# A linear-attention and gated-FFN layer on eight cores: the second phase's order on five engines is changed

## The chip, the cores and the metric

One Trainium2 chip, all 8 of its cores. Each core computes one of the eight batch entries on its own; nothing is exchanged between them. The metric is device time in microseconds (us) of the slowest core.

## The reference

```
x = layernorm(x + attn(x)); x = layernorm(x + ffn(x))       # x: 8 x 4096 x 1024, float32

attn:  q = softmax(x Wq, over the 1024 outputs)
       k = softmax(x Wk, over the 4096 positions);  v = x Wv
       ctx = k^T v / 8;   y = (q ctx / 1024) Wo + bo
ffn:   xr = mu_r x + (1 - mu_r) x_prev;  xk = mu_k x + (1 - mu_k) x_prev
       r = sigmoid(xr W_r);   out = r * (relu(xk W_k)^2 W_v)
```

`x_prev` is x one position earlier.

## The kernel before

The kernel is written in five programs, one for each engine, with semaphores between them; each engine does its instructions in the order written. A core's 4096 positions are cut in 8 windows of 512 (`NW`), a window in 4 tiles of 128 positions (`NT`).

**First phase** (to about 303 us). For each window and each eighth of the 1024 key columns, TensorE makes k (`k_step`), ScalarE its exponential, TensorE its transpose (`k_transpose`) and the product with x, G = k^T x (`g_step`), which VectorE adds up in `g_acc` with running maxima. P = Wv Wo is made on the way.

**Between the phases.** G is scaled by the inverse sums (`g_scale`, even eighths on ScalarE, odd ones on VectorE), transposed on TensorE (`g_transpose`), evicted (`gt_evict`, again even and odd), and M = G P is formed in 8 steps of two halves (`m_product`; `m_evict` by ScalarE and VectorE), so that attention is q M. In PSUM, eight banks are shared by all of this by hand.

**Second phase**, by windows w. *Queries* (`q_window`): four tiles of 32 matmuls (L440); VectorE takes the maximum (`q_max`, L805), ScalarE the exponential (`q_exp`, L640), TensorE transposes (L456), ScalarE evicts (`q_evict`, L648). The fourth tile's transpose comes later (`q_transpose(w, 3)`). *u tiles* (L481): q M in 8 tiles; VectorE scales, adds x + bo, writes `xw` and takes statistics (`u_tile`, L820). POOL raises the variance to the power -1/2 (`rstd1`, L291), VectorE normalises (`h_apply`, L846, four instructions): `xw` holds h. *Transposes of h* (L496): eight steps, evicted by ScalarE to four buffers `hr` (`h_evict`). *Mixes* (`mix`, L855, L861, L863): a subtraction and two operations form xr and xk. *kf* (`kf_window`, L510): eight groups of 8 matmuls in banks 0 and 1; ScalarE does the relu (L684), VectorE the square (`kf_square`, L870). *c tiles* (`c_tile`, L528 and L541): eight, each 8 matmuls for r and 8 for the output, in banks 4, 5 and 6, 7; ScalarE does tanh (`r_tanh`, L694). *z tiles* (`z_tile`): VectorE multiplies with PSUM (L879), updates `xw` (L884: both inputs, `th` and `xw`, lie in SBUF), takes statistics (L888). POOL makes scale and shift in three small operations (`rstd2`), ScalarE applies them (`out_apply`, L701), SyncE stores, and then loads x of window w+3 in the same buffer.

The windows are interleaved. In the loop over w each engine does this, and the order is that of the code:

- TensorE: kf(w), u tiles of w+1 (for w from 1 to 6), c tiles 0 and 1, transposes of h(w+1) 0 to 3, c tiles 2 to 7 with the other transposes between them, queries of w+2. Output half of c tile j waits for z tile j-2; kf(w) waits for all mixes of w.
- VectorE: squares, u tiles of w+1, z tile 0, `h_apply(w+1)`, z tile 1, mixes and z tiles in turn, q maxima of w+2 among the last mixes.
- ScalarE: relus (the fourth q evict among them), tanh and evictions, `out_apply(w, 0)` behind tanh 6, `q_window(w+2)`, `out_apply(w, 1)`.
- POOL: `rstd1(w+1)`, `rstd2(w, 0)`, the load of `xq` for w+3, `rstd2(w, 1)`, `add_bo(w+2)` (L287: four instructions that add bo to `xw`, both inputs in SBUF). `add_bo` of 0, 1 and 2 stand ahead of the loop.

Of the kernel before, what the change touches and what calls it, by code (L numbers as in the profile page):

```python
# [8 lines left out]
ALU = mybir.AluOpType  # L9
# [7 lines left out]
NW = N // T  # L17
# [4 lines left out]
EPS = 1e-5  # L22
# [4 lines left out]
def build_nc():  # L27
# [146 lines left out]
    htm = sem("htm"); htv = sem("htv"); hli = sem("hli"); vdd = sem("vdd"); mixc = sem("mixc")  # L174
    kfm = sem("kfm"); kfr = sem("kfr"); kas = sem("kas")
    rmm = sem("rmm"); thv = sem("thv"); owm = sem("owm"); zt = sem("zt"); zev = sem("zev")
    vb2 = sem("vb2"); va2 = sem("va2"); vv2 = sem("vv2")
    gp2 = sem("gp2"); gq2 = sem("gq2"); pw2 = sem("pw2"); oap = sem("oap")

    def xt_loaded(w):  # L180

# [39 lines left out]
    def gpsimd_program(e):  # L221
# [69 lines left out]
            e.tensor_tensor(rs1[:], ve1[:], mhalf[:], ALU.pow).then_inc(pw1, 1)  # L291

        def rstd2(w, half):
            a, b = 2 * half, 2 * half + 2
            n = 2 * w + half + 1
            mean = mv2[w % 2][:].rearrange("p (t s) -> p t s", s=2)[:, a:b, 0]
            e.wait_ge(vv2, n)
            e.tensor_tensor(rs2[w % 2][:, a:b], ve2[w % 2][:, a:b], mhalf[:, a:b],
                            ALU.pow).then_inc(gp2, 1)
            e.wait_ge(gp2, n)  # L300
            e.tensor_tensor(nmr2[w % 2][:, a:b], mean, rs2[w % 2][:, a:b], ALU.mult).then_inc(gq2, 1)
            e.wait_ge(gq2, n)
            e.tensor_scalar(nmr2[w % 2][:, a:b], nmr2[w % 2][:, a:b], -1.0, 0.0, ALU.mult,
                            ALU.add).then_inc(pw2, 1)

        load_xq(0)
        e.wait_ge(lsm, 48)
# [5 lines left out]
        add_bo(2)  # L313
        rstd1(1)
        for w in range(NW):
            if w >= 1 and w + 1 < NW:
                rstd1(w + 1)
            rstd2(w, 0)
            if w + 3 < NW:
                load_xq(w + 3)  # L320
            rstd2(w, 1)
            if w >= 1 and w + 2 < NW:
                add_bo(w + 2)


    def tensor_program(e):
# [55 lines left out]
        def g_transpose(c):  # L382
            if c % 2 == 0:
                e.wait_ge(gsa, c // 2 + 1)
            else:
                e.wait_ge(gsv, c // 2 + 1)
            if c < 2:
                e.wait_ge(tev, NS)
            elif c % 2 == 0:
                e.wait_ge(gta, c // 2)  # L390
            else:
                e.wait_ge(gtv, c // 2)
            for i in range(8):
                m = e.transpose(bank_bf(2 + c % 2)[:, i * 128:(i + 1) * 128],
                                gs[:, c * D + i * 128:c * D + (i + 1) * 128], id_b[:])
            m.then_inc(gtm, 1)

        def m_product(c):
            if c % 2 == 0:
                e.wait_ge(gta, c // 2 + 1)  # L400
            else:
                e.wait_ge(gtv, c // 2 + 1)
            for h in range(2):
                if c < 2:
                    e.wait_ge(gac, 2 * NS)
                elif h == 0:
                    e.wait_ge(mea, c - 1)
                else:
                    e.wait_ge(mev, c - 1)
                for i in range(8):  # L410
                    m = e.matmul(bank(4 + 2 * (c % 2) + h),  # L411
                                 gt[:, i * D + 128 * c:i * D + 128 * (c + 1)],
                                 p_sb[:, i * D + 512 * h:i * D + 512 * (h + 1)],
                                 start=(i == 0), stop=(i == 7))
                m.then_inc(mmm, 1)

        def q_tile(w, t):
            n = NT * w + t
            if t == 0:
                e.wait_ge(l_xq, 16 * (w + 1))  # L420
                if w == 0:
                    e.wait_ge(l_wq, 16)
                    e.wait_ge(gta, 4)
                    e.wait_ge(gtv, 4)
                else:
                    e.wait_ge(uev, 8 * w)
            elif t == 1:
                if w == 0:
                    e.wait_ge(mea, 7)
                    e.wait_ge(mev, 7)  # L430
                elif w == 1:
                    e.wait_ge(qex, NT)
                else:
                    e.wait_ge(thv, 8 * (w - 1))
            else:
                e.wait_ge(qex, n - 1)
            b = 2 + 2 * (t % 2)
            for i in range(8):
                for h in range(2):
                    m = e.matmul(bank(b + h), xq[:, i * T + 128 * t:i * T + 128 * (t + 1)],  # L440
                                 wq[:, i * D + 512 * h:i * D + 512 * (h + 1)],
                                 start=(i == 0), stop=(i == 7))
            m.then_inc(qmm, 1)

        def q_transpose(w, t):
            n = NT * w + t
            e.wait_ge(qex, n + 1)
            if t >= 2 or w == 1:
                e.wait_ge(qev, n - 1)
            elif w == 0:  # L450
                e.wait_ge(mea, 8)
                e.wait_ge(mev, 8)
            else:
                e.wait_ge(zt, 8 * (w - 1) - 1 + t)
# [14 lines left out]
        def u_tile(w, j):  # L469
            t, h = j // 2, j % 2  # L470
            if w == 0 and j == 0:
                e.wait_ge(mea, 8)
                e.wait_ge(mev, 8)
            if h == 0:
                e.wait_ge(qev, NT * w + t + 1)
            if j < 2:
                e.wait_ge(qex, NT * w + 3)
            else:
                e.wait_ge(uev, 8 * w + j - 1)
            for d in range(8):  # L480
# [65 lines left out]
        for s in range(NS + 2):  # L546
            if s == P_STEP:
                p_product()
            if s < NS:
                k_step(s)  # L550
            if 1 <= s <= NS:
                k_transpose(s - 1)
            if s >= 2:
                g_step(s - 2)
        g_transpose(0)
        for c in range(8):
            if c < 7:
                g_transpose(c + 1)
            m_product(c)
        q_window(0)  # L560
        q_transpose(0, 3)
        for j in range(8):
            u_tile(0, j)
        q_window(1)
# [25 lines left out]
    def scalar_program(e):  # L590
# [88 lines left out]
        def kf_relu(w, q_left):  # L679
            if w:  # L680
                e.wait_ge(owm, 8 * w)
            for m in range(8):
# [2 lines left out]
                             scale=1.0).then_inc(kfr, 1)  # L685
                if m == 2 and q_left is not None:
                    q_evict(q_left, 3)

        def r_tanh(w, j):
            n = 8 * w + j  # L690
# [19 lines left out]
                k_exp(s)  # L710
        e.wait_ge(siv, 1)
        e.wait_ge(kmm, NS)
        for c in (0, 2, 4, 6):
            g_scale(c)
        gt_evict(0)
        for c in range(8):
            if c in (1, 3, 5):
                gt_evict(c + 1)
            m_evict(c)
        q_window(0)  # L720
        q_evict(0, 3)
        q_window(1)
        for c in range(4):
            h_evict(0, c)
# [3 lines left out]
        for w in range(NW):  # L728
# [11 lines left out]
                    out_apply(w, 0)  # L740
            if w + 2 < NW:
                q_window(w + 2)
            out_apply(w, 1)


    def vector_program(e):
# [125 lines left out]
        def z_tile(w, j):  # L872
# [14 lines left out]
            e.wait_ge(zev, n + 1)  # L887
            e.bn_stats(bs2[:, 6 * j:6 * (j + 1)], xs).then_inc(vb2, 1)  # L888
            if h == 1:
                if j == 1 and w >= 2:  # L890
                    e.wait_ge(pw2, 2 * (w - 1))
                e.wait_ge(vb2, n + 1)
                e.bn_aggr(mv2[w % 2][:, 2 * t:2 * t + 2], bs2[:, 12 * t:12 * t + 12]).then_inc(va2, 1)
            if j in (3, 7):
                e.wait_ge(va2, NT * w + t + 1)
                var = mv2[w % 2][:].rearrange("p (t s) -> p t s", s=2)[:, t - 1:t + 1, 1]
                e.tensor_scalar(ve2[w % 2][:, t - 1:t + 1], var, EPS, None,
                                ALU.add).then_inc(vv2, 1)

        for s in range(NS + 2):  # L900
            if s < NS:
# [5 lines left out]
            if s == NS:  # L907
# [6 lines left out]
                e.wait_ge(kmm, NS)  # L914
                g_scale(1)
                g_scale(3)
        e.wait_ge(gac, 2 * NS)
        g_scale(5)
        g_scale(7)
        gt_evict(1)  # L920
        for c in range(8):
            if c in (2, 4, 6):
                gt_evict(c + 1)
            m_evict(c)
        e.memset(hl[1][:], 0.0).then_inc(hli, 1)
        for t in range(NT):
            q_max(0, t)
        q_sums(0)
        for j in range(8):
            u_tile(0, j)  # L930
# [11 lines left out]
        for w in range(NW):  # L942
            kf_square(w)
            if 1 <= w < NW - 1:
# [1 line left out]
                for j in range(8):  # L946
                    u_tile(w + 1, j)
                moments1(w + 1)
            z_tile(w, 0)
            if w + 1 < NW:  # L950
                h_apply(w + 1)
            z_tile(w, 1)
            if w + 1 == NW:
                for j in range(2, 8):
# [70 lines left out]
```

## Time and profile before

| | |
|---|---|
| median of 3 runs | 1038.8 us (1037.61 to 1110.73) |
| profiled execution | 1037.85 us, its span 1036.2 us on core 5; the cores' spans are 1028.8 to 1036.2 us |
| TensorE busy (matmul) | 921.6 us, 89% of the span |
| VectorE busy | 638.8 us, 62% |
| ScalarE busy | 348.1 us, 34% |
| POOL busy | 142.9 us, 14% |
| mean DMA rate | 72 GB/s |

The span runs from the first to the last instruction of the core that is shown. PE is TensorE, DVE is VectorE, ACT is ScalarE, POOL is GpSimd, SPq is SyncE's queue. L12 is line 12 of the kernel before. In a timeline, bracketed time is idle time of the engine ahead of the row, with what ended it. A row can merge several instructions (x4). The end of a matmul group overlaps the start of the next by some 0.15 us.

### The profile page before, as it was taken

How to read it: one execution, taken by the hardware profiler on the slowest of the kernel's cores; microseconds unless marked ns; L12 is line 12 of the kernel's file. 1: busy time of each engine (PE TensorE's matmuls, PEld its weight loads, DVE VectorE, ACT ScalarE, POOL GpSimd, SP SyncE). 2: the span in 40 equal slices, each digit the busy share in tenths (PEclk: the TensorE clock that was granted, in tenths of full speed). 3: DMA queues.
4: the chain of work that ended last, by engine and by line, in shares of the span. 5: the costliest groups of instructions: out<-in, count | busy, mean ns of one | idle time of the engine just before them, and what ended most of it. 6: DMA issues, size and time to landing. Idle time of an engine off the chain costs nothing.

```text
span 1036.2 us, 14326 instructions; the slowest of 8 cores (1028.8 to 1036.2 us)
## 1 busy us (share of the span) xinstructions
PE 921.6 (89%) x4672; PEld 444.0 (43%) x4672; DVE 638.8 (62%) x1018; ACT 348.1 (34%) x729; POOL 142.9 (14%) x138
## 2 busy tenths in 40 slices
PE   0699999999989996799999999899899899899696
PEld 0244444444434443244444444445445444344242
DVE  0256660666662268678389588578668668938834
ACT  0234443444442313134323513513514413242322
POOL 4010010000003123000000400400400311400100
PEclk9899999999999999999999999999999999999898
DMA  9939997698204312001601601411320240110202
GB/s 122 138 50 163 138 143 123 89 140 139 41 4 161 94 29 41 0 1 41 163 1 42 152 11 42 90 74 42 67 97 16 48 142 1 41 42 0 82 1 82
DMA packets 42888, 74.85 MB, mean 72 GB/s; under 512 B 3776, under 2 KB 24256, under 8 KB 42816
## 3 DMA queue, kind: packets, MB, share of 16 engines
q0 software_dynamic: 31376, 39.85, 26.5%
q1 hardware_dynamic: 11440, 34.09, 8.9%
q8 instruction: 39, 0.64, 0.3%
q14 instruction: 33, 0.27, 0.1%
HBM read 97.00 MB, written 16.78 MB: 110 GB/s over the span
## 4 chain that ended last, share of the span: by engine, by line
PE 62%; DVE 20%; issue 10%; DMA 3%; ACT 3%; POOL 1%; DVEq 1%; ACTq 0%; POOLq 0%
PE pd L362 11%; PE pd L336 10%; PE pd L510 10%; PE pd L481 9%; PE pd L440 6%; DVE xw L884 4%; DVE dd L855 4%; DVE th L879 3%; PE pd L528 3%; DMA xn<-x 3%; PE pd L541 3%; DVE xk L863 3%; PE pd L411 3%; PE pd L377 3%; DVE bs L888 2%
## 5 line engine op out<-in xcount | busy, mean ns | idle before, releaser
L336 PE MATMUL pd<-xt,wk_sb 128*128 128x512 bf16 x512 | 124.1, 387 | 27.2 <-DMA wk_sb<-wk 27.2
L510 PE MATMUL pd<-xk,wk_sb 128*128 128x512 bf16 x512 | 120.2, 396 | 26.2 <-DVE xk L863 13.6
L362 PE MATMUL pd<-xn,kn 128*128 128x512 bf16 x512 | 122.5, 383 | 6.5 <-DMA xn<-x 6.5
L528 PE MATMUL pd<-wr_sb,xr 128*128 128x512 bf16 x512 | 121.5, 380 | 0.0
L481 PE MATMUL pd<-m_sb,qT 128*128 128x512 bf16 x512 | 114.4, 382 | 7.9 <-DVE xw L820 7.9
L541 PE MATMUL pd<-wv_sb,ka 128*128 128x512 bf16 x512 | 120.9, 379 | 0.0
L440 PE MATMUL pd<-wq_sb,xq 128*128 128x512 bf16 x512 | 115.7, 382 | 1.0 <-DVE xw L820 1.0
L870 DVE TENSOR_TENSOR ka<-ka 128x512 bf16<-128x512 bf16 x64 | 46.9, 749 | 90.4 <-ACT ka L684 90.3
L694 ACT ACTIVATE th<-pd 128x512 f32<-128x512 f32 x64 | 38.2, 597 | 173.2 <-PE pd L528 173.2
L771 DVE SCALAR_TENSOR_TENSOR g_acc<-g_acc,al,pd 128x512 f32<-128x512 f32 x112 | 83.5, 747 | 14.5 <-PE pd L362 1.3
L510 PEld LDWEIGHTS pd<-xk,wk_sb 128*128 128x128 bf16 x512 | 50.9, 101 | 90.8 <-issue 37.9
L336 PEld LDWEIGHTS pd<-xt,wk_sb 128*128 128x128 bf16 x512 | 50.8, 99 | 89.9 <-issue 32.1
L754 DVE TENSOR_REDUCE nmt<-pd 128x1 f32<-128x512 f32 x56 | 38.7, 691 | 80.0 <-PE pd L336 80.0
L287 POOL TENSOR_TENSOR xw<-xw,bo_b 128x1024 f32<-128x1024 f32 x32 | 76.9, 2433 | 49.7 <-DMA xw<-x 49.7
L606 ACT ACTIVATE kn<-pd 128x512 bf16<-128x512 bf16 x64 | 38.2, 598 | 129.2 <-PE pd L347 129.2
L481 PEld LDWEIGHTS pd<-m_sb,qT 128*128 128x128 bf16 x512 | 49.9, 98 | 69.1 <-issue 11.6
L541 PEld LDWEIGHTS pd<-wv_sb,ka 128*128 128x128 bf16 x512 | 50.1, 98 | 60.5 <-issue 0.5
L640 ACT ACTIVATE qn<-pd,nmx 128x1024 bf16<-128x1024 f32 x32 | 35.7, 1114 | 117.3 <-DVE nmx L805 117.3
L440 PEld LDWEIGHTS pd<-wq_sb,xq 128*128 128x128 bf16 x512 | 49.8, 99 | 58.8 <-issue 3.1
L528 PEld LDWEIGHTS pd<-wr_sb,xr 128*128 128x128 bf16 x512 | 50.5, 99 | 53.1 <-issue 0.8
L362 PEld LDWEIGHTS pd<-xn,kn 128*128 128x128 bf16 x512 | 47.7, 98 | 53.2 <-issue 8.3
L820 DVE SCALAR_TENSOR_TENSOR xw<-pd,rq,xw 128x512 f32<-128x512 f32 x64 | 47.6, 744 | 30.3 <-PE pd L481 30.1
(77 smaller groups left out, 1033.6 us busy)
## 6 DMA issues: line engine op xcount, KB each, us to landing
xw<-x SPq DMA_DIRECT2D x32, 512.0 KB, 5.5
out<-xw SPq DMA_DIRECT2D x32, 512.0 KB, 2.9
xn<-x POOLq DMA_DIRECT2D x8, 1024.0 KB, 11.7
xq<-xT POOLq DMA_DIRECT2D x8, 1024.0 KB, 14.1
xt<-xT POOLq DMA_DIRECT2D x7, 1024.0 KB, 10.3
wk_sb<-wk POOLq DMA_DIRECT2D x4, 512.0 KB, 24.6
wavT_sb<-wavT POOLq DMA_DIRECT2D x1, 2048.0 KB, 23.2
wo_sb<-wo POOLq DMA_DIRECT2D x1, 2048.0 KB, 34.8
```

The lines of the kernel that those rows point to most:

```text
L287: e.tensor_tensor(xs, xs, bo_b[:], ALU.add).then_inc(bod, 1)
L336: m = e.matmul(bank(s % 2), wk[:, i * D + 128 * c:i * D + 128 * (c + 1)], xt[w % 2][:, i * T:(i + 1) * T], start=(i == 0), stop=(i == 7))
L362: m = e.matmul(bank(4 + 2 * (s % 2) + h), kn[s % 2][:, t * 128:(t + 1) * 128], xn[w % 2][:, t * D + 512 * h:t * D + 512 * (h + 1)], start= ...
L440: m = e.matmul(bank(b + h), xq[:, i * T + 128 * t:i * T + 128 * (t + 1)], wq[:, i * D + 512 * h:i * D + 512 * (h + 1)], start=(i == 0), st ...
L481: m = e.matmul(bank(2 + h), qT[:, d * T + 128 * t:d * T + 128 * (t + 1)], m_sb[:, d * D + 512 * h:d * D + 512 * (h + 1)], start=(d == 0), ...
L510: i = e.matmul(bank(m % 2), wk2[:, k * D + 128 * m:k * D + 128 * (m + 1)], xk[:, k * T:(k + 1) * T], start=(k == 0), stop=(k == 7))
L528: m = e.matmul(bank(4 + j % 2), xr[w % 2][:, k * T + 128 * t:k * T + 128 * (t + 1)], wr[:, k * D + 512 * h:k * D + 512 * (h + 1)], start=( ...
L541: m = e.matmul(bank(6 + j % 2), ka[:, k * T + 128 * t:k * T + 128 * (t + 1)], wv2[:, k * D + 512 * h:k * D + 512 * (h + 1)], start=(k == 0 ...
L771: e.scalar_tensor_tensor(g, g, al[w % 2][:, c:c + 1], b, ALU.mult, ALU.add).then_inc(gac, 1)
L820: e.scalar_tensor_tensor(xs, bank(2 + h), rq[w % 2][:, t:t + 1], xs, ALU.mult, ALU.add).then_inc(uev, 1)
L855: e.tensor_tensor(dd[c % 2][:], now, before, ALU.subtract).then_inc(vdd, 1)
L870: e.tensor_tensor(k, k, k, ALU.mult).then_inc(kas, 1)
```

## The change

- TensorE does the first query window after the last `g_step`, ahead of the transposes of G and of M; the transpose of query 3 stands behind G's second transpose. The waits on banks follow. ScalarE and VectorE take the first window's exponentials, evictions and maxima ahead of G's evictions, between their scalings of G.
- VectorE does `h_apply(w+1)` ahead of z tile (w, 0), not behind it.
- ScalarE does `out_apply(w-1, 1)` behind relu 3 of window w, not ahead of relu 0; the last window's stays at the end.
- POOL does `add_bo(w+2)` right behind `rstd1(w+1)`, once `h_apply(w+1)` is over (w = 1 to 5), not at the end of the loop's body.
- The mean is negated by VectorE in one small instruction more; POOL's `rstd2` has two operations, not three.

```
@@ gpsimd: rstd2 @@
             e.wait_ge(vv2, n)
-            e.tensor_tensor(rs2[w % 2][:, a:b], ve2[w % 2][:, a:b], mhalf[:, a:b],
-                            ALU.pow).then_inc(gp2, 1)
+            e.tensor_tensor(rs2[w % 2][:, r], ve2[w % 2][:, r], mhalf[:, r], ALU.pow).then_inc(gp2, 1)
             e.wait_ge(gp2, n)
-            e.tensor_tensor(nmr2[w % 2][:, a:b], mean, rs2[w % 2][:, a:b], ALU.mult).then_inc(gq2, 1)
-            e.wait_ge(gq2, n)
-            e.tensor_scalar(nmr2[w % 2][:, a:b], nmr2[w % 2][:, a:b], -1.0, 0.0, ALU.mult,
-                            ALU.add).then_inc(pw2, 1)
+            e.tensor_tensor(nmr2[w % 2][:, r], nm2[w % 2][:, r], rs2[w % 2][:, r],
+                            ALU.mult).then_inc(pw2, 1)
@@ gpsimd: loop @@
         for w in range(NW):
-            if w >= 1 and w + 1 < NW:
+            if 1 <= w < NW - 1:
                 rstd1(w + 1)
+                if w + 2 < NW:
+                    e.wait_ge(hap, NT * (w + 2))
+                    add_bo(w + 2)
             rstd2(w, 0)
             if w + 3 < NW:
                 load_xq(w + 3)
             rstd2(w, 1)
-            if w >= 1 and w + 2 < NW:
-                add_bo(w + 2)
@@ tensor: waits of g_transpose, m_product, q_tile, q_transpose, u_tile @@
             if c < 2:
-                e.wait_ge(tev, NS)
+                e.wait_ge(qex, 3)
...
-                if c < 2:
-                    e.wait_ge(gac, 2 * NS)
+                if c == 0:
+                    e.wait_ge(qex, 4)
+                elif c == 1:
+                    e.wait_ge(qev, 4)
...
-                    e.wait_ge(gta, 4)
-                    e.wait_ge(gtv, 4)
+                    e.wait_ge(tev, NS)
...
                 if w == 0:
-                    e.wait_ge(mea, 7)
-                    e.wait_ge(mev, 7)
+                    e.wait_ge(gac, 2 * NS - 2)
...
-            if j < 2:
+            if j < 2 and w == 0:
+                e.wait_ge(gta, 4)
+                e.wait_ge(gtv, 4)
+            elif j < 2:
                 e.wait_ge(qex, NT * w + 3)
@@ tensor: order @@
+        q_window(0)
         g_transpose(0)
         for c in range(8):
             if c < 7:
                 g_transpose(c + 1)
+            if c == 0:
+                q_transpose(0, 3)
             m_product(c)
-        q_window(0)
-        q_transpose(0, 3)
@@ scalar: kf_relu @@
                 if m == 2 and q_left is not None:
                     q_evict(q_left, 3)
+                if m == 3 and w:
+                    out_apply(w - 1, 1)
@@ scalar: order @@
-        for c in (0, 2, 4, 6):
-            g_scale(c)
+        g_scale(0)
+        g_scale(2)
+        g_scale(4)
+        q_exp(0, 0)
+        g_scale(6)
+        q_exp(0, 1)
+        q_evict(0, 0)
+        q_exp(0, 2)
+        q_evict(0, 1)
+        q_exp(0, 3)
+        q_evict(0, 2)
         gt_evict(0)
+        q_evict(0, 3)
...
-        q_window(0)
-        q_evict(0, 3)
...
             if w + 2 < NW:
                 q_window(w + 2)
-            out_apply(w, 1)
+        out_apply(NW - 1, 1)
@@ vector: z_tile @@
-                var = mv2[w % 2][:].rearrange("p (t s) -> p t s", s=2)[:, t - 1:t + 1, 1]
-                e.tensor_scalar(ve2[w % 2][:, t - 1:t + 1], var, EPS, None,
-                                ALU.add).then_inc(vv2, 1)
+                e.tensor_scalar(nm2[w % 2][:, r], m[:, r, 0], -1.0, None, ALU.mult)
+                e.tensor_scalar(ve2[w % 2][:, r], m[:, r, 1], EPS, None, ALU.add).then_inc(vv2, 1)
@@ vector: order @@
-        e.wait_ge(gac, 2 * NS)
         g_scale(5)
+        q_max(0, 0)
         g_scale(7)
+        for t in range(1, NT):
+            q_max(0, t)
         gt_evict(1)
...
-        for t in range(NT):
-            q_max(0, t)
         q_sums(0)
...
-            z_tile(w, 0)
             if w + 1 < NW:
                 h_apply(w + 1)
+            z_tile(w, 0)
             z_tile(w, 1)
```

## Rows read from the trace of the kernel before

**Rows 1.** Waits of TensorE in the whole span: us in total, times, longest.
```profile
PE pd L496 <- DVE xw L846: 14.6, 7, 2.1
...
PE pd L510 <- ACT ka L684: 12.6, 6, 2.5
PE pd L456 <- ACT qn L640: 10.4, 9, 3.3
```

**Rows 2.** Stretches: c tiles and queries of w=3, queries of w=5; busy per engine, clock.
```profile
687.53:722.74 35.21, 33.07 (x162) 17.18 (x160) 30.69 (x53) 13.05 (x34) 2.85 (x4) 0.95 0.05 19
722.74:738.80 16.06, 15.31 (x89) 7.54 (x88) 11.89 (x18) 5.44 (x8) 0.00 (x0) 1.00 0.07 27
...
886.86:908.45 21.59, 17.29 (x90) 8.08 (x89) 19.56 (x18) 5.23 (x8) 11.99 (x7) 0.92 0.02 7
```

**Rows 3.** Timeline of TensorE: start us, us, instructions, idle before.
```profile
305.14 1.05 PE L394 MATMUL pd<-id_b,gs 128*128 128x128 bf16 x16 [1.66 <-ACT gs L617]
309.20 6.33 PE L411 MATMUL pd<-p_sb,gt 128*128 128x512 bf16 x16 [3.00 <-ACT gt L624]
...
360.03 0.61 PE L456 MATMUL pd<-id_b,qn 128*128 128x128 bf16 x8 [2.49 <-ACT qn L640]
...
730.56 0.61 PE L456 MATMUL pd<-id_b,qn 128*128 128x128 bf16 x8 [0.75 <-ACT qn L640]
731.01 3.62 PE L440 MATMUL pd<-wq_sb,xq 128*128 128x512 bf16 x16
...
901.84 1.01 PE L456 MATMUL pd<-id_b,qn 128*128 128x128 bf16 x8 [3.28 <-ACT qn L640]
902.65 4.91 PE L440 MATMUL pd<-wq_sb,xq 128*128 128x512 bf16 x16
```

**Rows 4.** Timeline of VectorE in w=0 (first row) and w=3.
```profile
445.75 0.69 DVE L879 SCALAR_TENSOR_TENSOR th<-th,pd 128x512 f32<-128x512 f32 x1 [2.35 <-PE pd L541]
...
691.26 0.69 DVE L879 SCALAR_TENSOR_TENSOR th<-th,pd 128x512 f32<-128x512 f32 x1 [0.84 <-PE pd L541]
...
693.46 2.97 DVE L846 TENSOR_SCALAR xw<-xw,mv,rs 128x1024 f32<-128x1024 f32 x4
...
698.89 0.69 DVE L855 TENSOR_TENSOR dd<-hr 128x512 f32<-128x512 f32 x1
699.70 0.75 DVE L861 SCALAR_TENSOR_TENSOR xr<-dd,mur_sb,hr 128x512 bf16<-128x512 f32 x1
...
704.00 0.69 DVE L879 SCALAR_TENSOR_TENSOR th<-th,pd 128x512 f32<-128x512 f32 x1 [0.77 <-PE pd L541]
...
727.39 1.22 DVE L805 TENSOR_REDUCE nmx<-pd 128x1 f32<-128x1024 f32 x1
```

**Rows 5.** Timeline of POOL in w=3 and w=5.
```profile
690.56 1.02 POOL L291 TENSOR_TENSOR rs<-ve,mhalf 128x4 f32<-128x4 f32 x1 [21.11 <-DVE ve L839]
...
741.44 9.65 POOL L287 TENSOR_TENSOR xw<-xw,bo_b 128x1024 f32<-128x1024 f32 x4
...
893.45 10.59 POOL L287 TENSOR_TENSOR xw<-xw,bo_b 128x1024 f32<-128x1024 f32 x4
```

**Rows 6.** Timeline of VectorE beside POOL's adds: ahead of w=0, and in w=5.
```profile
394.67 6.99 DVE L855 TENSOR_TENSOR dd<-hr 128x512 f32<-128x512 f32 x1 [1.38 <-ACT hr L676]
...
893.55 2.80 DVE L861 SCALAR_TENSOR_TENSOR xr<-dd,mur_sb,hr 128x512 bf16<-128x512 f32 x1
...
900.16 1.69 DVE L855 TENSOR_TENSOR dd<-hr 128x512 f32<-128x512 f32 x1
901.95 2.65 DVE L861 SCALAR_TENSOR_TENSOR xr<-dd,mur_sb,hr 128x512 bf16<-128x512 f32 x1
```

**Rows 7.** ScalarE's output scaling, SyncE's load of x, and the load's size and landing.
```profile
742.01 2.37 ACT L701 ACTIVATE xw<-xw,nmr,rs 128x1024 f32<-128x1024 f32 x2
...
671.39 1.76 SPq L195 DMA_DIRECT2D xw<-x  x4
...
xw<-x SPq DMA_DIRECT2D x32, 512.0 KB, 5.5
```

More of the change, by code:

```diff
@@ L117, in build_nc @@
     ve2 = [tiny(f"ve2{i}", NT) for i in range(2)]
+    nm2 = [tiny(f"nm2{i}", NT) for i in range(2)]
     rs2 = [tiny(f"rs2{i}", NT) for i in range(2)]
@@ L176, in build_nc @@
     rmm = sem("rmm"); thv = sem("thv"); owm = sem("owm"); zt = sem("zt"); zev = sem("zev")
-    vb2 = sem("vb2"); va2 = sem("va2"); vv2 = sem("vv2")
-    gp2 = sem("gp2"); gq2 = sem("gq2"); pw2 = sem("pw2"); oap = sem("oap")
+    vb2 = sem("vb2"); va2 = sem("va2"); vv2 = sem("vv2"); gp2 = sem("gp2"); pw2 = sem("pw2"); oap = sem("oap")
     def xt_loaded(w):
@@ L293, in rstd2 @@
         def rstd2(w, half):
-            a, b = 2 * half, 2 * half + 2
+            r = slice(2 * half, 2 * half + 2)
             n = 2 * w + half + 1
-            mean = mv2[w % 2][:].rearrange("p (t s) -> p t s", s=2)[:, a:b, 0]
             e.wait_ge(vv2, n)
-            e.tensor_tensor(rs2[w % 2][:, a:b], ve2[w % 2][:, a:b], mhalf[:, a:b],
-                            ALU.pow).then_inc(gp2, 1)
+            e.tensor_tensor(rs2[w % 2][:, r], ve2[w % 2][:, r], mhalf[:, r], ALU.pow).then_inc(gp2, 1)
             e.wait_ge(gp2, n)
-            e.tensor_tensor(nmr2[w % 2][:, a:b], mean, rs2[w % 2][:, a:b], ALU.mult).then_inc(gq2, 1)
-            e.wait_ge(gq2, n)
-            e.tensor_scalar(nmr2[w % 2][:, a:b], nmr2[w % 2][:, a:b], -1.0, 0.0, ALU.mult,
-                            ALU.add).then_inc(pw2, 1)
+            e.tensor_tensor(nmr2[w % 2][:, r], nm2[w % 2][:, r], rs2[w % 2][:, r],
+                            ALU.mult).then_inc(pw2, 1)
         load_xq(0)
@@ L428, in q_tile @@
                 if w == 0:
-                    e.wait_ge(mea, 7)
-                    e.wait_ge(mev, 7)
+                    e.wait_ge(gac, 2 * NS - 2)
                 elif w == 1:
-                    e.wait_ge(qex, NT)
+                    e.wait_ge(mea, 8)
+                    e.wait_ge(mev, 8)
                 else:
@@ L447, in q_transpose @@
             e.wait_ge(qex, n + 1)
-            if t >= 2 or w == 1:
+            if t >= 2:
                 e.wait_ge(qev, n - 1)
             elif w == 0:
+                e.wait_ge(gac, 2 * NS)
+            elif w == 1:
                 e.wait_ge(mea, 8)
@@ L786, in g_scale @@
         def g_scale(c):
+            e.wait_ge(gac, 2 * (NS - 8 + c + 1))
             e.tensor_scalar(gs[:, c * D:(c + 1) * D], g_acc[:, c * D:(c + 1) * D],
@@ L889, in z_tile @@
             if h == 1:
-                if j == 1 and w >= 2:
-                    e.wait_ge(pw2, 2 * (w - 1))
                 e.wait_ge(vb2, n + 1)
@@ L894, in z_tile @@
             if j in (3, 7):
+                m, r = mv2[w % 2][:].rearrange("p (t s) -> p t s", s=2), slice(t - 1, t + 1)
+                if w >= 2:
+                    e.wait_ge(pw2, 2 * (w - 1))
                 e.wait_ge(va2, NT * w + t + 1)
-                var = mv2[w % 2][:].rearrange("p (t s) -> p t s", s=2)[:, t - 1:t + 1, 1]
-                e.tensor_scalar(ve2[w % 2][:, t - 1:t + 1], var, EPS, None,
-                                ALU.add).then_inc(vv2, 1)
+                e.tensor_scalar(nm2[w % 2][:, r], m[:, r, 0], -1.0, None, ALU.mult)
+                e.tensor_scalar(ve2[w % 2][:, r], m[:, r, 1], EPS, None, ALU.add).then_inc(vv2, 1)
         for s in range(NS + 2):
```

## The prediction

> **What bounds the kernel now.** I read the page's busy shares first: TensorE is busy for most of the span, so only what removes or adds a TensorE wait, or slows its clock, counts. Next came TensorE's list of waits [rows 1]. Three rows of it belong to the windows of the second phase: the transposes of h wait for `h_apply` (L846, 14.6 us in seven waits), the kf products wait for the relus (12.6 us in six), the q transposes for the exponentials (10.4 us in nine). Then the stretches of one window [rows 2]: 35.2 us of c tiles and 16.1 us of queries, then kf and u; every middle window repeats them (w=3 stands for w=1 to 4). Last, the order of VectorE inside a window [rows 4], since the diff moves its work.
>
> The point of this reading: VectorE is the second chain. From `h_apply(w+1)` to the end of the mixes it runs without a gap to speak of. In w=3 the last z tile ends and the first q max starts at once, at 727.39 [rows 4], though the c tiles ended at 722.74 and the first query tile needs only 3.6 us more [rows 3], so its product was ready near 726.3. From that max on TensorE follows: exponential, transpose (the 0.75 us wait at 730.56 [rows 3]), three more query tiles, kf at 738.81. So **a wait taken from the c tiles is given back at the q transposes unless VectorE's chain gets shorter too**, and what lengthens VectorE's chain behind `h_apply` goes one for one into the time.
>
> **M and the first queries.** Removed: the wait of 1.66 us for the first scaled G, 3.00 us for the first evicted transpose, 2.49 us for the last query's exponential [rows 3]: 7.15 us. The query tiles now run while ScalarE and VectorE scale G. What is late next: the exponential of query 3 still comes after its tile, and only two G transposes (0.45 us each) more stand in between, so of 2.49 about 1.5 stays. Behind it ScalarE does evict 2 and G's first evict before M can begin; the nearest row is the 3.00 us wait of the same eviction, the lower bound is 0, I take 1.5. The first u tile waits for the last two evictions of M, which the query window used to hide; nearest is the 0.75 us wait for an exponential [rows 3], and an eviction is followed by a longer release, so I take 1.0 (0.5 to 1.5). That is 7.15 - 4.0 = 3.1 us won. The first 16 M products took 6.33 us where 16 products of that shape take 3.62 at 731.01 [rows 3]; the idle ahead of them halves, so I count half of that 2.7: 1.4. **Sum -4.5 us, bounds -2 and -8.** Loads of x come some 3 us later, since ScalarE's last `g_scale` stands behind an exponential; they are wanted far later. `add_bo(0)` and `(1)` run beside evictions from PSUM as they do now: nothing.
>
> **Window 0.** VectorE sits idle 2.35 us before z tile 0 [rows 4], with the inputs of `h_apply(1)` long there. Now `h_apply` fills it, the transposes of h find their input, and no bo is added in this window. **-2.5 us** (-2 to -3.5 with the slow clock behind that wait).
>
> **kf phases of windows 1 to 6.** `out_apply` of 2.37 us [rows 7] stood between the last q evict and the first relu. It now stands behind relu 3; relu 4 has its product only 1.7 us after relu 3 had its own, so the scaling pushes it by some 1.2 us, which two banks absorb except for about 0.3. Six waits of 12.6 us [rows 1] less 6 x 0.3: **-10.8 us** (bounds -12.6 and -6). Window 7 has no such wait (VectorE's mixes end last there): nothing, +0.2 at most. The output scaling of the very last half stays where it was.
>
> **h_apply first, windows 1 to 6.** The transposes of h would wait about 0.4 instead of 2.1 us. But `h_apply` must wait for POOL's power, 690.56 + 1.02 = 691.6 [rows 5], while z tile 0 started at 691.26 [rows 4]. VectorE's chain starts 0.4 us later: +2.4 in six windows. In w=2 to 4 it wins back the gap of 0.77 us ahead of z tile 2: -2.3. **Net 0.** This is the edit named first, and in these windows I expect nothing of it.
>
> **The adds of bo.** Today POOL's four adds of window w+2 run in the kf phase, 9.65 us from 741.44 [rows 5], beside the squares, which TensorE needs only after all u tiles and half of c tile 0. In window 5 alone they run earlier, at 893.45, beside the end of the mixes. There [rows 6] an op that takes 0.75 us took 2.80, another 2.65, and a subtraction 1.69 instead of 0.68; the four adds themselves stretched to 10.59 us. So a VectorE instruction with two inputs in SBUF waits for the POOL add under way, and then gets its turn. The price is in [rows 2]: window 5's query stretch took 21.59 us, not 16.06: 5.5 us.
> The change puts all adds of w+2 (w=1 to 5) right behind `h_apply(w+1)`, that is beside z tiles 0 and 1 and the first mix. Laying it out in w=3: adds at 694.8, 697.1, 699.9, 702.7, ending 705.5. VectorE: z 0's product with PSUM is free, its update of `xw` (th and xw, both in SBUF) waits 1.65; z 1's update waits 0.6; the mix's subtraction 0.8; its next op 2.0. Together **+5.1 us on VectorE**, in a place where it has no slack (a z tile 2.2, a mix 2.1 us, back to back [rows 4]), and c tile 4 and the following then wait for z tiles. With the 0.75 us exponential wait it arrives at the q transposes in full. Windows 1 to 4: 4 x 5.1 = 20.4. Window 5: 5.1 less the 5.5 that leaves = -0.4. **Sum +20.0.**
> For this one: the Trainium skill, "SBUF — State Buffer", section "Who interferes with whom", says that VectorE with two SBUF inputs and a GpSimd instruction that reads SBUF exclude each other for the whole instruction; the rows agree, with 2.80 against 0.75 us. By that rule the change's new wait on `hap` protects `h_apply`, but z tiles and mixes stay exposed.
> Bounds: nothing, if the adds fall on instructions that they don't touch; and 8.6 us per window, if VectorE is shut out until all four adds are over. That happened at 394.67, where one subtraction took 6.99 us [rows 6]. I let them take turns, since the rows from 893.55 to 901.95 do, in the longer overlap and with the same kinds of instruction as the z tiles and the mix.
> **Clock.** In windows 1 to 4 the first q transpose will wait some 3 us. After 3.28 us of idle in window 5 the transpose took 1.01 instead of 0.61 and the tile 4.91 instead of 3.62 us [rows 3], 1.7 us in all, as at the lower of the clock's two levels for part of it. Taken as 1.0 each, 0 to 1.7: **+4.0**.
> **POOL's shorter chain.** One of three small operations goes, VectorE gets one (0.17 us): on the last tile -0.2 us. Elsewhere hidden.
>
> **Sum:** -4.5 - 2.5 - 10.8 + 0 + 20.0 + 4.0 - 0.2 = +6.0. The profiled execution took 1037.85 us (span 1036.2), 0.95 below the median of the three runs, 1038.8. 1037.85 + 6.0 = 1043.9; I forecast **1044 us**.
>
> **Rivals.**
> 1. *Full lock-out.* The `xw` update of z 0 waits until all four adds are over, as at 394.67: 8.6 instead of 5.1 us in five windows, +17.5, so **1061 us**, slower by 2%. For it: the 6.99 us row, on the same pair of engines with the add already running. Against: 893.45, where adds and VectorE alternate. It decides from 8.2 us per window on. Chance 0.12.
> 2. *No collision that matters.* The adds find VectorE on PSUM operands or lose to it: windows 1 to 4 pay nothing, window 5's 5.5 and the clock term go too. -4.5 - 2.5 - 10.8 - 5.5 - 0.2 = -23.5: **1014 us**. For it: each add meets at most one instruction, and two of a z tile's three read SBUF once. Against: the stretched instructions of [rows 6]. Chance 0.10.
> 3. *x not there.* The output scaling is 5 us later, so are the last stores and the load behind them (671.39 for window 5's x, 5.5 us to land [rows 7]): near 684 instead of 679, against adds at 694.8. 11 us of margin; if gone, rstd2 queues behind the adds on POOL, ScalarE stalls in `out_apply` ahead of tanh 7: some +3 us per window, **1056 us**. Chance 0.05.
> The forecast has the rest, 0.73, with a range of its own from 1033 to 1053 (M +2.5/-3.5, kf +5/-2, adds and clock +/-5).
>
> **Chances.** To leave out no more than 2 in 10, the range takes in the forecast's own, rival 3 and most of the way to the others: 1027 to 1060. 2% (20.8 us, about what a measurement tells from no change) puts the borders at 1018 and 1059.6. Faster: most of rival 2, 0.08. Slower: most of rival 1, 0.09. Same: 0.83.
>
> **What would show it.** L496's wait for L846 falls from 14.6 to under 4 us and L510's wait for the relus from 12.6 to under 3; new waits of c tiles (L541) and longer ones of L456 take their place, 5 us or more in windows 1 to 4. L884, L855 and L861 show maxima of 2 to 3 us right behind L846; the squares (L870) no longer stretch. The stretch from c tile 0 to kf grows from 51.3 to some 56 us in w=1 to 4. The first u tile starts near 356 instead of 360.5. Wrong, if L884 and L855 keep 0.7 us, or one of them shows 8 us; or if the transposes of h or kf still wait.

## Result and the profile after

The changed kernel takes 1043.9 us (median of 4 runs, 1042.45 to 1044.44) against 1038.2 us (median of 4) before: a ratio of 1.0058 with a 95% interval of 1.0040 to 1.0076. It is slower, by about half a per cent. Some executions show a lower granted clock on several cores and take longer (e7 below: 1036.0 us beside 1009.5 to 1010.8), and the 1110.7 us among the four before counts as one: medians here are of all executions, ratios and intervals leave such ones out. The profiled execution took 1042.45 us, the span is 1040.4 us (core 7); before it was 1037.85 and 1036.2 us.

Waits of TensorE in the whole span, kernel after (us in total, times, longest); they answer to [rows 1]. L499 was L496, L513 was L510, L544 was L541.

```profile
PE pd L456 <- ACT qn L644: 18.5, 7, 3.3
PE pd L544 <- DVE th L894: 17.7, 14, 2.4
PE pd L513 <- DVE xk L878: 15.9, 2, 11.5
...
PE pd L499 <- DVE xw L861: 1.8, 6, 0.3
```

Both waits that the change aimed at are gone: 14.6 us of the transposes of h became 1.8, the 12.6 us of kf for the relus have no row any more. In their place stand 17.7 us of c tiles that wait for VectorE's z tiles, a wait that had no row before, and 18.5 instead of 10.4 us for the exponentials.

VectorE in w=3 after; it answers to the second to fifth row of [rows 4] and to [rows 6]:

```profile
689.74 2.98 DVE L861 TENSOR_SCALAR xw<-xw,mv,rs 128x1024 f32<-128x1024 f32 x4 [1.26 <-POOL rs L291]
692.63 0.68 DVE L894 SCALAR_TENSOR_TENSOR th<-th,pd 128x512 f32<-128x512 f32 x1
693.43 2.40 DVE L899 SCALAR_TENSOR_TENSOR xw<-th,xw 128x512 f32<-128x512 f32 x1
695.93 0.70 DVE L903 BATCH_NORM_STATS2 bs<-xw 128x6 f32<-128x512 f32 x1
696.54 0.67 DVE L894 SCALAR_TENSOR_TENSOR th<-th,pd 128x512 f32<-128x512 f32 x1
697.32 1.28 DVE L899 SCALAR_TENSOR_TENSOR xw<-th,xw 128x512 f32<-128x512 f32 x1
...
699.66 1.69 DVE L870 TENSOR_TENSOR dd<-hr 128x512 f32<-128x512 f32 x1
701.47 2.64 DVE L876 SCALAR_TENSOR_TENSOR xr<-dd,mur_sb,hr 128x512 bf16<-128x512 f32 x1
704.04 0.74 DVE L878 SCALAR_TENSOR_TENSOR xk<-dd,muk_sb,hr 128x512 bf16<-128x512 f32 x1
```

POOL at the same time (answers to [rows 5]):

```profile
688.62 1.01 POOL L291 TENSOR_TENSOR rs<-ve,mhalf 128x4 f32<-128x4 f32 x1 [29.13 <-DVE ve L854]
692.92 10.64 POOL L287 TENSOR_TENSOR xw<-xw,bo_b 128x1024 f32<-128x1024 f32 x4 [3.30 <-DVE xw L861]
```

`h_apply` starts 0.1 us after POOL's power, with no add beside it. Then four instructions with two inputs in SBUF meet four adds, one each: 2.40, 1.28, 1.69 and 2.64 us where 0.69, 0.69, 0.68 and 0.75 are normal. That is 1.71 + 0.59 + 1.01 + 1.89 = 5.2 us lost. Between them the products with PSUM (L894) and the statistics (L903, one input) keep their time under the same adds.

TensorE in the same window (answers to [rows 3] from 730.56 on):

```profile
692.97 1.06 PE L499 MATMUL pd<-id_f,xw 128*128 128x128 f32 x8 [0.31 <-DVE xw L861]
...
707.64 1.89 PE L544 MATMUL pd<-wv_sb,ka 128*128 128x512 bf16 x8 [2.37 <-DVE th L894]
...
717.01 1.89 PE L544 MATMUL pd<-wv_sb,ka 128*128 128x512 bf16 x8 [1.00 <-DVE th L894]
...
733.45 0.65 PE L456 MATMUL pd<-id_b,qn 128*128 128x128 bf16 x8 [3.33 <-ACT qn L644]
733.89 5.30 PE L438 MATMUL pd<-wq_sb,xq 128*128 128x512 bf16 x16
```

The 1.8 us saved at the transposes come back as 4.3 us at the c tiles (2.37 and 1.00 are shown, 0.27 and 0.70 are the others), then 3.33 at the first q transpose, and behind it a query tile at a lower clock, 5.30 instead of 3.62 us.

Set side by side, the time between marks on TensorE (first kf product, first c tile, first u tile) adds up to the difference of the two spans, 4.1 us:

| stretch | before | after | difference | forecast |
|---|---|---|---|---|
| last g step to first u tile | 57.2 | 51.5 | -5.7 | -4.5 |
| window 0, c tiles and queries | 51.0 | 48.6 | -2.4 | -2.5 |
| kf and u tiles, windows 1 to 6 | 185.1 | 170.4 | -14.6 | -10.8 |
| c tiles and queries, windows 1 to 4 | 204.3 | 231.4 | +27.1 | +23.7 |
| the same, window 5 | 55.8 | 57.2 | +1.3 | 0.0 |
| the same, window 6 | 43.6 | 44.1 | +0.5 | +0.4 |
| kf of window 7 to the end | 54.4 | 53.1 | -1.4 | -0.2 |
| the rest | | | -0.7 | 0 |
| sum | | | +4.1 | +6.1 |

In the forecast's column the clock's +4.0 and the gap won back (-2.3) stand with windows 1 to 4, and the 0.4 us of `h_apply` with each window (2.4 less 2.3, which the forecast took as 0, hence 6.1 and not 6.0). The differences are rounded after they were formed. The rest is 0.3 us in the u tiles and first mixes ahead of window 0 and 0.4 us in the first phase.

Where TensorE waits for VectorE's chain shows best when each window is cut once more, at its first q transpose. From c tile 0 to there, windows 1 to 4 take 191.0 us instead of 171.4 (+19.6); from there to kf 40.4 instead of 33.0 (+7.5).

### The profile page after: what moved, and what is told of

Its sections match the earlier page's. It is cut to its first block, busy times and chain, and to the rows that moved or that the text cites. A ratio compares the mean times of both kernels' runs of the same rounds, so it can differ in the third digit from the quotient of the medians.

```text
span 1040.1 us, 14325 instructions; the slowest of 8 cores (1034.6 to 1040.4 us)
## 1 busy us (share of the span) xinstructions
PE 922.3 (89%) x4672; PEld 440.7 (42%) x4672; DVE 638.6 (61%) x1034; ACT 345.4 (33%) x729; POOL 141.2 (14%) x122
## 4 chain that ended last, share of the span: by engine, by line
PE 61%; DVE 23%; issue 9%; DMA 3%; ACT 2%; POOL 1%; DVEq 1%; ACTq 0%; POOLq 0%
PE pd L513 11%; PE pd L359 11%; PE pd L333 10%; PE pd L484 9%; PE pd L438 7%; DVE xw L899 5%; DVE dd L870 4%; DVE xk L878 4%; DVE th L894 3%; DMA xn<-x 3%; PE pd L410 3%; PE pd L374 3%; PE pd L544 2%; DVE bs L903 2%; PE pd L531 2%
## 5 line engine op out<-in xcount | busy, mean ns | idle before, releaser
L544 PE MATMUL pd<-wv_sb,ka 128*128 128x512 bf16 x512 | 122.5, 383 | 19.3 <-DVE th L894 19.3
L513 PE MATMUL pd<-xk,wk_sb 128*128 128x512 bf16 x512 | 116.7, 385 | 16.7 <-DVE xk L878 15.9
L438 PE MATMUL pd<-wq_sb,xq 128*128 128x512 bf16 x512 | 121.9, 396 | 1.0 <-DVE xw L835 1.0
L287 POOL TENSOR_TENSOR xw<-xw,bo_b 128x1024 f32<-128x1024 f32 x32 | 81.0, 2561 | 69.2 <-DMA xw<-x 52.6
L885 DVE TENSOR_TENSOR ka<-ka 128x512 bf16<-128x512 bf16 x64 | 27.2, 425 | 93.9 <-ACT ka L688 93.4
L544 PEld LDWEIGHTS pd<-wv_sb,ka 128*128 128x128 bf16 x512 | 49.1, 98 | 84.1 <-issue 28.9
L513 PEld LDWEIGHTS pd<-xk,wk_sb 128*128 128x128 bf16 x512 | 49.5, 99 | 78.7 <-issue 24.7
(77 smaller groups left out, 1042.4 us busy)
## 6 DMA issues: line engine op xcount, KB each, us to landing
xt<-xT POOLq DMA_DIRECT2D x7, 1024.0 KB, 10.4
```

The lines of the kernel that those rows point to most:

```text
L287: e.tensor_tensor(xs, xs, bo_b[:], ALU.add).then_inc(bod, 1)
L513: i = e.matmul(bank(m % 2), wk2[:, k * D + 128 * m:k * D + 128 * (m + 1)], xk[:, k * T:(k + 1) * T], start=(k == 0), stop=(k == 7))
L544: m = e.matmul(bank(6 + j % 2), ka[:, k * T + 128 * t:k * T + 128 * (t + 1)], wv2[:, k * D + 512 * h:k * D + 512 * (h + 1)], start=(k == 0 ...
```

## Experiments

e1 to e4 stood beside the kernel before at 1037.6 us, e5, e6, e7 and e10 at 1036.5, e8 and e9 at 1037.5, e12 at 1037.4; ratios are to it.

**The adds put back** (`e1_adds_back`), on the kernel after:

```
             if 1 <= w < NW - 1:
                 rstd1(w + 1)
-                if w + 2 < NW:
-                    e.wait_ge(hap, NT * (w + 2))
-                    add_bo(w + 2)
...
             rstd2(w, 1)
+            if w >= 1 and w + 2 < NW:
+                add_bo(w + 2)
```

> The changed kernel, with the adds of bo alone put back at the end of the loop's body. Theory (the adds beside z tiles and mixes cost VectorE 5 us and the slow clock behind the wait for the exponential up to 1.7 us, per window, in windows 1 to 4; all other parts together win some 18 to 20 us): c tiles and queries of windows 1 to 4 fall from 57.5 to about 51 us each, window 5 stays near 56, in all about 1016 us. Rival A (the new order of z tile and h_apply is what lengthens VectorE's chain): no more than 5 us are won, 1039 us. Rival B (adds beside the squares cost as much there, now that the relus come earlier): 1035 to 1044 us.

1018.6 us, ratio to before 0.9818 (0.9799 to 0.9837). The one edit costs the changed kernel some 25 us; all its other parts together win 19. From c tile to kf windows 1 to 4 take 53.9, 50.6, 50.9 and 52.3 us. Up to the first q transpose they take 170.2 us together, 20.8 less than with the moved adds, 5.2 for each window; behind it 37.5, still more than the 33.0 of the kernel before. The c tiles' waits for VectorE have no row, and all 64 updates of `xw` are at their normal time again (minimum, median, maximum in ns):

```profile
L898 DVE SCALAR_TENSOR_TENSOR xw<-th,xw x64: 691/693/694, 441.4 to 1008.5; 128x512 f32<-128x512 f32 x64
```

Rivals A and B are out. The time is 2.6 us above the theory's; in windows 1 and 4 the queries behind the exponential wait take 2.9 and 1.7 us more than at the full clock.

**The moved adds alone** (`e2_adds_alone`), on the kernel before:

```
                 rstd1(w + 1)
+                if w + 2 < NW:
+                    e.wait_ge(hap, NT * (w + 2))
+                    add_bo(w + 2)
...
-            if w >= 1 and w + 2 < NW:
-                add_bo(w + 2)
```

> The kernel before, with the moved adds of bo as the only change (behind h_apply, which here follows z tile 0). Theory: VectorE loses at least 5 us in each of windows 1 to 4, +5.5 to 7 us each with the clock, and window 5 gives back what it lost before: slower by 22 to 30 us, about 1064 us. Rival (the adds do harm only together with h_apply ahead of z tile 0, as z tile 0's update and its statistics lie beside them): +10 us or less, 1048 us.

1073.6 us, 1.0344 (1.0325 to 1.0363): +36 us, above the 22 to 30 that I expected; the rival is out. With z tile 0 ahead of `h_apply`, the adds meet z tile 1 and the whole first mix:

```profile
531.29 2.41 DVE L885 SCALAR_TENSOR_TENSOR xw<-th,xw 128x512 f32<-128x512 f32 x1
...
534.77 1.69 DVE L856 TENSOR_TENSOR dd<-hr 128x512 f32<-128x512 f32 x1
536.58 2.64 DVE L862 SCALAR_TENSOR_TENSOR xr<-dd,mur_sb,hr 128x512 bf16<-128x512 f32 x1
539.14 2.83 DVE L864 SCALAR_TENSOR_TENSOR xk<-dd,muk_sb,hr 128x512 bf16<-128x512 f32 x1
```

That is 6.7 us lost per window, not 5.2. What is more: windows 1 to 4 take 233.6 us from c tile to kf instead of 204.3, and kf and u 189.1 instead of 185.1, as more kf phases run at the lower clock behind their wait (12.21 instead of 10.52 us for 48 products), and behind the first q transpose windows 1 to 4 take 38.0 us instead of 33.0. So `h_apply` first makes the moved adds cheaper, since its z tile 0 lies beside them with two of three instructions that they don't touch.

**h_apply first alone** (`e3_h_first_alone`), on the kernel before:

```
-            z_tile(w, 0)
             if w + 1 < NW:
                 h_apply(w + 1)
+            z_tile(w, 0)
             z_tile(w, 1)
```

> The kernel before, with h_apply ahead of z tile 0 as the only change. Theory (VectorE's chain sets the time; h_apply must wait for POOL's power): the wait of the h transposes falls from 14.6 to under 4 us, the waits for the exponentials grow by about as much, window 0 wins 2.5 us, the whole -2 us, 1036 us. Rival (TensorE's waits add up, what is taken away is won): -12 us, 1026 us.

1042.4 us, 1.0049 (1.0032 to 1.0065): slower by 4.8 us, neither the theory's -2 nor the rival's -12. The waits moved as expected, and more than that:

```profile
PE pd L456 <- ACT qn L640: 22.6, 9, 3.1
...
PE pd L496 <- DVE xw L846: 1.9, 6, 0.3
```

```profile
693.06 2.98 DVE L846 TENSOR_SCALAR xw<-xw,mv,rs 128x1024 f32<-128x1024 f32 x4 [1.27 <-POOL rs L291]
```

```profile
731.51 0.61 PE L456 MATMUL pd<-id_b,qn 128*128 128x128 bf16 x8 [3.05 <-ACT qn L640]
731.96 5.30 PE L440 MATMUL pd<-wq_sb,xq 128*128 128x512 bf16 x16
```

```profile
721.40:741.40 20.00, 16.95 (x89) 7.91 (x88) 13.94 (x21) 5.45 (x8) 0.00 (x0) 0.91 0.02 8
```

VectorE waits 1.27 us for POOL's power, where before it waited 0.84 and then did z tile 0. The idle time of TensorE, 2.1 us at the transposes and 0.75 at the exponential before, is now one of 3.1 us, and the tile behind it takes 5.30 instead of 3.62 us (the last fence is the stretch of the queries, at a granted clock of 0.91; before it was 1.00 [rows 2]). Windows 1 to 6 take 6.8 us more from c tile to kf; window 0, where the edit fills real idle time, wins 2.5.

The cut at the first q transpose tells where the 6.8 us are. Ahead of it windows 1 to 5 take 212.8 us, 213.2 before: no gain and no loss, as the theory said. Behind it they take 53.7 us, 46.9 before, at the lower clock now in each of windows 1 to 4 and before in none of them. In the kernel before the clock falls elsewhere, behind the wait of 2.1 us at the transposes of h, and of these windows in 2 to 4 only (the rows are w=1 and w=3, clock 1.00 and 0.56):

```profile
534.00:537.00 3.00, 2.21 (x17) 1.81 (x18) 2.69 (x6) 1.81 (x8) 0.00 (x0) 1.00 0.00 0
...
696.60:700.10 3.50, 3.37 (x17) 2.82 (x18) 3.08 (x6) 2.06 (x9) 0.00 (x0) 0.56 0.00 0
```

There it costs less: the first q transpose comes 43.0 to 43.2 us behind c tile 0 in these three windows, and 42.0 and 41.9 in windows 1 and 5. The kf and u tiles of windows 1 to 6 take 2.0 us more as well, since three of the kf phases run at the lower clock instead of two.

**Output scaling behind relu 3 alone** (`e4_scale_alone`), on the kernel before:

```
                     q_evict(q_left, 3)
+                if m == 3 and w:
+                    out_apply(w - 1, 1)
...
-            out_apply(w, 1)
+        out_apply(NW - 1, 1)
```

> The kernel before, with the output scaling behind relu 3 as the only change. Theory: six waits of kf for the relus go, 12.6 us down to about 1.8: -10.8 us and some clock behind them, 1026 us. Rival (VectorE's chain is the bound here too, the waits come back at the next transposes of h or exponentials): -3 us or less, 1035 us.

1023.35 us, 0.9865 (0.9850 to 0.9880): -14.2 us. Of the six waits one of 0.2 us is left:

```profile
PE pd L510 <- ACT ka L684: 0.2, 1, 0.2
```

That is 12.4 us of waits, and kf phases at the full clock where two of six were not. The gain is not given back: from c tile to kf windows 1 to 6 take 304.3 us, 303.7 before.

**First queries ahead of M alone** (`e5_queries_first_alone`): the parts of the diff for `g_transpose`, `m_product`, the waits of `q_tile`, `q_transpose` and `u_tile`, and the order ahead of the loop on TensorE, ScalarE and VectorE, on the kernel before:

```
+        q_window(0)
         g_transpose(0)
         for c in range(8):
             if c < 7:
                 g_transpose(c + 1)
+            if c == 0:
+                q_transpose(0, 3)
             m_product(c)
-        q_window(0)
-        q_transpose(0, 3)
...
```

> The kernel before, with the first queries ahead of G's transposes and M as the only change. Theory (three waits of 7.15 us give way to three shorter ones, and M's first products run at the full clock): -5 to -6 us, 1032 us, as the changed kernel's own trace suggests. Rival (what is won ahead of the loop is lost again at the mixes of window 0, where POOL's third set of adds shuts VectorE out): -1 us, 1037 us.

1032.8 us, 0.9955 (0.9938 to 0.9972): -3.7 us. It lies between the two, with an interval (-2.9 to -6.4 us) that holds the theory and not the rival. Its profiled run reaches the first c tile at 436.7 us against 442.0 before, -5.3, and its span is 4.9 us shorter; the trace of the kernel before is of an execution of 1037.85 us, 1.4 above this group's median, so little of the 5.3 is lost further on. The three parts alone give -3.7 - 14.2 + 4.8 = -13.1, and e1, with all three and POOL's shorter `rstd2`, won 19.0; so together they are worth some 6 us more. Pairs were not tried; the last step below (e7 to e10) points at `h_apply` first, which costs 2.4 us in company and 6.8 alone.

**Adds in kf phase in window 5 too** (`e6_adds_in_kf`), on `e1_adds_back`:

```
             if w >= 1 and w + 2 < NW:
+                e.wait_ge(qmm, NT * (w + 3))
                 add_bo(w + 2)
```

> The changed kernel with the adds of bo back at the end of the loop's body, and in window 5 too only once the queries' products are done, so that all of them run beside kf's squares. Theory: window 5's c tiles and queries fall from 56 to about 51 us as well, against e1_adds_back (1018.6 us) -4 to -5 us: 1014 us. Rival (window 5's adds then delay POOL's next power and h_apply): 1018 us.

1013.2 us, 0.9774 (0.9759 to 0.9789): 5.4 us less than e1. From c tile to kf window 5 takes 50.6 us instead of 56.2 in e1 (55.8 before).

**The third set of adds earlier** (`e7_adds_clear`), on `e6_adds_in_kf`:

```
         add_bo(1)
+        add_bo(2)
         rstd1(0)
         load_xq(2)
-        add_bo(2)
```

> As e6_adds_in_kf, and the third set of adds (window 2) right behind the second, so that it runs beside evictions of M and u tiles, whose inputs lie in PSUM, not beside the first mixes. Theory: the subtraction of 6.99 us takes 0.7, VectorE is the bound from there to kf of window 0, so -6 us against e6_adds_in_kf: 1008 us. Rival (TensorE's u tiles of window 1 are the bound there): -2 us, 1012 us.

1010.5 us, 0.9745 (0.9729 to 0.9761): 2.7 us less. The subtraction is at its normal time, but the u tile behind it now waits for TensorE, as the rival said:

```profile
388.72 0.69 DVE L870 TENSOR_TENSOR dd<-hr 128x512 f32<-128x512 f32 x1 [1.38 <-ACT hr L680]
...
393.91 0.75 DVE L835 SCALAR_TENSOR_TENSOR xw<-pd,rq,xw 128x512 f32<-128x512 f32 x1 [2.98 <-PE pd L484]
```

**h_apply first in window 0 only** (`e10_h_first_once`), on `e7_adds_clear`:

```
-            if w + 1 < NW:
+            if w == 0:
                 h_apply(w + 1)
             z_tile(w, 0)
+            if 1 <= w < NW - 1:
+                h_apply(w + 1)
             z_tile(w, 1)
```

> As e7_adds_clear, with h_apply ahead of z tile 0 in window 0 only; in windows 1 to 6 it follows it, as in the kernel before. Theory (in windows 1 to 6 the early h_apply starts VectorE's chain 0.4 us later and gathers TensorE's idle time in one wait of 3 us, behind which the clock falls for about 1.7 us; split in 2.1 and 0.7 us it falls less often): 5 to 8 us faster than e7_adds_clear. Rival (the 4.9 us that h_apply first cost alone came from somewhere else, or the 2.1 us wait costs as much clock, as in four of seven windows before): no difference beyond 2 us.

1008.1 us, 0.9726 (0.9711 to 0.9740), the fastest of all: 2.8% under the kernel before. Against e7 it is 2.4 us, in the direction of the theory, well short of its 5 to 8, and the two intervals overlap at their ends. In w=3 the stretch takes 50.5 instead of 50.9 us, both at the full clock. So the clock's part of `h_apply`'s price is not fixed: in e3 the clock fell behind the 3 us wait, in w=3 of e7 it did not.

```profile
713.00 0.61 PE L456 MATMUL pd<-id_b,qn 128*128 128x128 bf16 x8 [0.92 <-ACT qn L644]
713.44 3.62 PE L438 MATMUL pd<-wq_sb,xq 128*128 128x512 bf16 x16
```

The cut at the first q transpose shows what the split wait gives and takes. Behind the cut windows 1 to 5 take 41.2 us, all at the full clock, 45.9 in e7. Ahead of it windows 3 and 4 are 0.4 us shorter each, as the theory had it. But in windows 1, 2 and 5 the clock falls behind the wait of 2.1 us at the transposes of h (0.95 up to the queries), and the first q transpose comes 0.4 to 1.1 us later. That is the rival's second condition, and it takes back 1.8 us of the 4.6.

**No adds** (`e8_no_adds`), on the kernel after; the output lacks bo:

```
-                e.tensor_tensor(xs, xs, bo_b[:], ALU.add).then_inc(bod, 1)
...
-                e.wait_ge(bod, NT * w + t + 1)
+                e.wait_ge(l_xw[w % 3], 64 * (w // 3 + 1))
```

> The changed kernel without the adds of bo (the output lacks bo, which no other part touches; the u tiles wait for the load of x instead). Theory: the adds cost the changed kernel what e1_adds_back won and a little more, since those ahead of the loop and in window 5 go too: 1010 to 1013 us, as e6_adds_in_kf and e7_adds_clear, so that beside the squares the adds cost nothing. Rival (they cost time there too): 1005 us or less.

1010.4 us, 0.9734 (0.9715 to 0.9754): the same as e7, in which all 32 adds are done. In e7 they cost the kernel nothing measurable, though they still stretch the squares beside them (mean 0.94 us, median 0.43, longest 2.58); in the changed kernel they cost 33 us.

**Memsets in the adds' place** (`e9_memsets`, and `e12_more_memsets` with ten for four), on `e8_no_adds`:

```
             for t in range(10):
                 if 10 * w + t:
                     e.wait_ge(bod, 10 * w + t)
                 e.memset(bo_b[:], 0.0).then_inc(bod, 1)
```

> As e8_no_adds, with a memset of 128x1024 float32 by POOL in the place of each add: POOL is as busy at the same places but only writes SBUF. Theory (the collision is over the reading of a second SBUF input, as the Trainium skill has it in 'SBUF - State Buffer', 'Who interferes with whom'; the case's rows so far show only POOL instructions that read): as e8_no_adds within 2 us, VectorE's updates of xw stay at 0.7 us. Rival (any long POOL instruction shuts VectorE out): the updates take over 1 us and the time grows by 5 us or more.

> As e9_memsets (1010.6 us, four memsets of 4.2 us in all, against 10.6 us of the adds), with ten memsets in each place, some 10.4 us, so that POOL is as long at it as with the adds (the output lacks bo). Theory (only a POOL instruction that reads SBUF collides with VectorE's second input): 1010 to 1012 us, updates of xw stay at 0.7 us. Rival (the four memsets were only too short to matter): updates of xw and subtractions over 1 us, 1016 us or more.

1010.6 us, 0.9733 (0.9717 to 0.9749), and 1010.5 us, 0.9740 (0.9723 to 0.9757). In e12 POOL is busy as long as with the adds (10.59 us; in e9 4.16), at the same place, and VectorE's updates of `xw` (second fence: e12's group, mean in ns) don't notice:

```profile
518.31 10.59 POOL L288 MEMSET bo_b<- 128x1024 f32 x10 [3.33 <-DVE xw L862]
```

```profile
L900 DVE SCALAR_TENSOR_TENSOR xw<-th,xw 128x512 f32<-128x512 f32 x64 | 44.4, 693 | 7.3 <-DVE th L895 0.5
```

So it isn't POOL's being busy, nor its writes: it is its reads against VectorE's second SBUF input. It is not `xw` as a shared tile either, since the mixes that were stretched (dd<-hr, xr<-dd) don't touch it. This is what the Trainium skill states ("SBUF — State Buffer", "Who interferes with whom"): a GpSimd instruction that only writes SBUF does not contend. These two runs show that half of the rule, which the rows before could not.

## Why the prediction was right, and where it was not

**The adds of bo** decided the sign, and that step held: 5.2 us per window on VectorE where 5.1 was laid out, one instruction for each add (1.71, 0.59, 1.01 and 1.89 where 1.65, 0.6, 0.8 and 2.0 were taken). The full price was passed to TensorE through c tiles and the first exponential: 5.2 us for each window between the changed kernel and e1. The edit undone gave 25 us, made alone it cost 36. The full lock-out and the collision that doesn't matter are both out for this place.

**VectorE's chain.** That a wait taken from the transposes of h would be given back held (14.6 to 1.8 us, no gain in windows 1 to 6). Up to the first q transpose the terms add up to 20.4 + 1.6 - 2.3 = +19.7 us in windows 1 to 4, and +19.6 came. But **the step "h_apply first, windows 1 to 6: net 0" failed**: alone it costs 6.8 us there (e3), all of it behind the first q transpose. I counted the later start of the chain and the gap won back, and forgot that idle time gathered in one place slows what follows: a wait of 3 us, behind which the clock fell in every window at 1.6 to 1.7 us each, took the place of one of 2.1 us, behind which it fell in three windows at 1.1 us each.

**The clock** is the term that was too small: +4.0 was taken for windows 1 to 4, and behind the first q transpose they lost 7.5. I had charged it to the adds alone; 4.6 us of it come without any moved add (37.5 us against 33.0, e1), and with the moved adds alone it is 5.0 (e2). In the company of the other parts `h_apply` first costs less: 2.4 us between e7 and e10, at the edge of what is measured.

**kf phases**: the mechanism held, the size was off: -14.6 us in the trace and -14.2 alone, not -10.8. The remainder of 0.3 us per window wasn't there, and two kf phases had run at the lower clock behind their wait, which I left out of the term.

**M and the first queries**: -5.7 us in the trace (-4.5, inside the bounds), with the waits of 1.60, 1.22 and 1.41 us where 1.5, 1.5 and 1.0 were taken, and M's first 16 products at the full clock, 3.61 instead of 6.33 us, where half of that was counted. Alone it gave 3.7 us. Window 0 came at -2.4 for -2.5; the end won 1.4 us rather than 0.2, which no experiment took apart.

**Third rival**: x was there; POOL waits for `h_apply` (3.30 us), not for the load.

The forecast of 1044 beside 1043.9 is closer than its terms, and that is luck: kf was 3.8 us too small a gain, windows 1 to 5 together 4.7 us too small a loss (3.5 of it the clock in windows 1 to 4), and these errors nearly cancel. The profiled execution after is also the fastest of its four: between the two profiled executions the change is +4.6 us, not +6.0.

## What to carry to other kernels

Before moving POOL's work, list which VectorE instructions lie beside it and which of them read two SBUF tensors; put reading POOL work beside PSUM evictions, statistics or work that nobody awaits (here the squares), where the adds cost nothing measurable, and never beside the chain that is the bound. A wait removed on the busiest engine is a gain only if the engine that feeds it next has slack: find that engine's own gapless chain first, and ask where the idle time, and the lower clock behind it, will turn up instead. When several edits are bundled, time each alone: here one of -14 and one of -4 us were hidden by one of +25.

## What was not expected of the hardware

- A VectorE instruction with two SBUF inputs and back-to-back POOL adds take turns: each add lets one through (four in 10.64 us, 5.2 us lost). Yet ahead of window 0 the same subtraction took 6.99 us under three adds [rows 6], on all eight cores and again in e1. What sets the two patterns apart was not found.
- Behind two to three microseconds of idle on TensorE the granted clock is sometimes lower and sometimes not. In e7 windows 4 and 5 have the same wait of 2.82 us at the first q transpose; the query tile behind it took 5.30 us in one and 3.62 in the other. In windows 2 and 3 of the kernel after, the query tile behind a wait of 3.05 and 3.33 us took 6.15 and 5.30 us; in e1 the clock of w=3's queries stayed at 1.00 with a wait of 3.12 us:

```profile
646.05 1.01 PE L456 MATMUL pd<-id_b,qn 128*128 128x128 bf16 x8 [3.05 <-ACT qn L644]
646.86 6.15 PE L438 MATMUL pd<-wq_sb,xq 128*128 128x512 bf16 x16
```

```profile
717.26 0.61 PE L455 MATMUL pd<-id_b,qn 128*128 128x128 bf16 x8 [3.12 <-ACT qn L643]
```

```profile
707.10:725.50 18.40, 15.29 (x89) 7.49 (x88) 14.03 (x22) 5.45 (x8) 0.00 (x0) 1.00 0.02 8
```

The first fence is the kernel after, the other two are e1 (the last is a stretch: its clock is the 1.00).
